# Cross-attention and FFN kernel: V and the last head's P are turned in a PSUM bank each, the projections share one bank

## The diff under test

The two PSUM banks of the projections become one, and the bank set free holds V's transposes, so that `t_bank` holds only the fourth head's P. The waits of `keys`, `values`, `fill` and `turn` follow the new owners: a projection now waits until the one just before it has been read, a `turn` waits for the `turn` before it, a `fill` for the `fill` before it. The positions in a slot stand in tables of 32 ticks (one old step is two ticks). TensorE's turns move from steps 4, 6, 10, 11 to ticks 8, 14, 20, 24 (steps 4, 7, 10, 12), V's fills from steps 1, 8, 13, 15 to ticks 2, 6, 10, 14 (steps 1, 3, 5, 7); the copies on ScalarE and VectorE move with them. Scores, P·V, projections, exponentials and the DMA of P stay within a tick or so of where they were, apart from their order inside a step.

```diff
-        p_bank = [ps(f"a_p{i}", [P, 512]) for i in range(2)]
+        p_bank = ps("a_p", [P, 512])
+        v_bank = ps("a_v", [P, 512])
         t_bank = ps("a_t", [P, 512])
...
-        V_FILL_AT = {1: 0, 8: 1, 13: 2, 15: 3}
-        T_FILL_AT = {4: 0, 6: 1, 10: 2, 11: 3}
-        PROJ_AT = {1: 0, 5: 1, 9: 2, 13: 3}
...
+        SCORES_AT = [2 * i for i in range(HPG * NCH)]
+        WEIGHTED_AT = [19 + 2 * j for j in range(KTILES)]
+        PROJECT_AT = [3, 11, 19, 27]
+        TURN_AT = [8, 14, 20, 24]
+        TURN_V_AT = [2, 6, 10, 14]
+
+        HIGH_AT = [a - 5 for a in WEIGHTED_AT]
+        EXPS_AT = [8 * u + 10 + 2 * part for u in range(HPG) for part in range(2)]
+        COPY_AT = [a + 2 for a in TURN_AT]
+        V_HIGH_AT = [a + 2 for a in TURN_V_AT]
+        V_COPY_AT = [22, 30, 6, 14]
+        K_HIGH_AT = [28, 28, 32, 32]
+        ROWS_COPY_AT = [24]
+
+        READ_AT = [4 * r + 4 for r in range(SPAIRS)]
+        HALVE_AT = [14, 22, 30]
+        K_TURN_AT = [22, 30, 6, 14]
+        K_LOW_AT = [30, 30, 34, 34]
+        V_LOW_AT = [a + 4 for a in TURN_V_AT]
+        NORMALISE_AT = [46]
+        SUM_AT, INVERT_AT, ROWS_TURN_AT = [16], [18], [20]
+
+        LOW_AT = [a - 4 for a in WEIGHTED_AT]
+        K_SUM_AT = [24, 32, 8, 16]
+        SPLIT_AT = [8]
+
+        STORE_P_AT = [17, 24, 31]
+        TURN_P_AT = [4, 5, 8, 12]
...
             def high(n, j):
                     act.wait_ge(pT_in[group], 16 * (n + 1))
-                    act.wait_ge(t_read, n * PGROUPS + group + 1)
+                    act.wait_ge(t_read, n * PGROUPS + group + 1 + READ_CREDIT)
...
             def keys(h, c, refilled=None):
-                if c >= 2:
-                    pe.wait_ge(k_mul, h * NCH + c - 1)
+                if c >= 1:
+                    pe.wait_ge(k_mul, h * NCH + c)
                 else:
-                    after(pe, vT_done, (h - 1) * NCH + c + 3)
-                project(wk_hl, p_bank[c % 2], start, width)
+                    after(pe, vT_done, h * NCH)
+                project(wk_hl, p_bank, start, width)
 
             def values(h, c):
-                if c < 2:
-                    pe.wait_ge(k_mul, h * NCH + c + 3)
+                if c == 0:
+                    pe.wait_ge(k_mul, (h + 1) * NCH)
                 else:
-                    pe.wait_ge(vT_done, h * NCH + c - 1)
-                project(wv_hl, p_bank[c % 2], start, width)
+                    pe.wait_ge(vT_done, h * NCH + c)
+                project(wv_hl, p_bank, start, width)
...
             def fill(h, i):
-                if i == 3:
-                    pe.wait_ge(v_lo, h * VFILLS + i)
-                else:
-                    after(pe, t_read, 2 * h * PGROUPS + (0, 2, 4)[i])
+                after(pe, v_lo, h * VFILLS + i)
...
-                    last = pe.transpose(t_bank[0:rows, (v % 4) * P:(v % 4 + 1) * P], vT[:, v * P:v * P + rows], ident[:, :])
+                    last = pe.transpose(v_bank[0:rows, (v % 4) * P:(v % 4 + 1) * P], vT[:, v * P:v * P + rows], ident[:, :])
...
-            def turn(n, t, h, g):
-                if g in (1, 3) or (t == 1 and g == 2):
-                    pe.wait_ge(t_read, n * PGROUPS + g)
-                else:
-                    pe.wait_ge(v_lo, h * VFILLS + (VFILLS if t == 1 else 1 + g // 2))
+            def turn(n, g):
+                pe.wait_ge(t_read, n * PGROUPS + g + READ_CREDIT)
```

More of the change, by code:

```diff
@@ L41 @@
 SPAIRS = HPG * NCH // 2
-STEPS = HPG * NCH
+TICKS = 32
 PARTS = [(0, 0), (0, 1), (1, 0)]
@@ L405, in attention_stage, with homes @@
         PIECES = NCH * DC
-        HALF_STEP = STEPS // 2
-        TAIL_J = 7
-        PV_FIRST = STEPS - TAIL_J
-        V_FILL_AT = {1: 0, 8: 1, 13: 2, 15: 3}
-        T_FILL_AT = {4: 0, 6: 1, 10: 2, 11: 3}
-        PROJ_AT = {1: 0, 5: 1, 9: 2, 13: 3}
[L417 to L431, removed]
+        HALF_SLOT = TICKS // 2
+        SCORES_AT = [2 * i for i in range(HPG * NCH)]
[22 more added lines that the diff above has]
+        TURN_P_AT = [4, 5, 8, 12]
+        STORE_O_AT = [47]
+        LOAD_Q_AT, LOAD_W_AT = [18], [16]
+        PIECE_AT = [22 + 3 * q for q in range(PIECES)]
+        def due(table, tick):
+            return [((at - tick) // TICKS, x) for x, at in enumerate(table) if at - tick in (0, TICKS)]
+        def homes(hs, t, left):
+            return [(hs, t, left), (hs, 0, left) if t == 1 else (hs - 1, 1, left + 1)]
         def there(index):
@@ L514, in turn_p, with slot @@
                     ).then_inc(pT_in[g], 16)
[L516 to L523, removed]
-                        load_mask(nb, 1)
[L525 to L534, removed]
+            def slot(hs, t, ticks, left, b=0, g=0, nb=0, ng=0, wg=0, refill=None, base=0, masks=False):
+                home = homes(hs, t, left)
+                for tick in ticks:
+                    for back, group in due(TURN_P_AT, tick):
+                        h, th, rest = home[back]
+                        if there(2 * h + th) and rest >= 0:
+                            turn_p(2 * h + th, th, group)
+                    for back, u in due(STORE_P_AT, tick):
+                        h, th, rest = home[back]
+                        if there(2 * h + th + 1) and rest >= th:
+                            store_p(2 * h + th + 1, 1 - th, u)
+                    for back, _ in due(STORE_O_AT, tick):
+                        h, th, rest = home[back]
+                        if there(2 * h + th):
+                            store_o(b, g, th, 2 * h + th)
+                    if tick == 2 and masks and t == 1:
+                        sp.wait_ge(s_read, (2 * hs + 2) * SPAIRS + READ_CREDIT)
+                        load_mask(nb, 1)
+                    if tick in LOAD_W_AT and left >= 2:
                         if t == 0:
@@ L540, in slot @@
                             load_w(wv, wg)
-                    if i == 8 and masks and t == 0:
-                        sp.wait_ge(s_read, (n + 1) * SPAIRS + READ_CREDIT)
+                    if tick == HALF_SLOT and masks and t == 0:
+                        sp.wait_ge(s_read, (2 * hs + 1) * SPAIRS + READ_CREDIT)
                         load_mask(nb, 0)
-                    if i == 8 and refill is not None and base == 0:
+                    if tick in LOAD_Q_AT and left >= 1 and there(2 * hs + t):
+                        sp.wait_ge(s_filled, (2 * hs + t + 1) * SPAIRS)
+                        load_q(nb, ng, t)
+                    if refill is not None and base == 0 and tick == HALF_SLOT:
                         sp.wait_ge(even_lo, b * (PIECES // 2) + CTX_CREDIT)
@@ L548, in slot @@
                             load_ctx(refill, q)
[L549 to L553, removed]
                     if refill is not None:
                         for q in range(CTX_SLOTS, PIECES):
-                            if PIECE_AT[q - CTX_SLOTS] + 1 == base + i:
+                            if PIECE_AT[q - CTX_SLOTS] + 2 == base + tick:
                                 sp.wait_ge([even_lo, odd_lo][q % 2], b * (PIECES // 2) + (q - CTX_SLOTS) // 2 + 1 + CTX_CREDIT)
@@ L572, in prologue @@
                 load_w(wk, 1)
-                slot(-1, 1, range(STEPS), 2, wg=1)
-                slot(0, 0, range(HALF_STEP), 2)
+                slot(-1, 1, range(TICKS), 2, wg=1)
+                slot(0, 0, range(HALF_SLOT), 2)
             def head(b, g, hg, kind):
@@ L625, in low, with slot @@
                                    in1=pT_hl[0:rows, j % RING, 0, :].bitcast(F32), op=ALU.subtract).then_inc(p_lo, 1)
[L627 to L634, removed]
+            def slot(hs, t, ticks, left, b=0, refill=None, base=0):
+                home = homes(hs, t, left)
+                for tick in ticks:
+                    for back, j in due(LOW_AT, tick):
+                        h, th, rest = home[back]
+                        if there(2 * h + th) and rest >= 0:
+                            low(2 * h + th, j)
+                    for back, c in due(K_SUM_AT, tick):
+                        h, th, rest = home[back]
+                        if th == (1 if c < 2 else 0) and rest >= 1 + th and there(2 * h + th + 1):
+                            keys_sum(h + 1 + th, c)
+                    if tick in SPLIT_AT and t == 0 and left >= 1:
                         split(wv_hl, wv_hi, wv_lo, hs + 1, 2 * hs + 4, (hs + 1) * 2 * NCH)
-                    if i == 4 and t == 1 and left >= 2:
+                    if tick in SPLIT_AT and t == 1 and left >= 2:
                         split(wk_hl, wk_hi, wk_lo, hs + 2, 2 * hs + 5, (hs + 1) * 2 * NCH + NCH)
[L638 to L643, removed]
                     if refill is not None:
                         for q in range(0, PIECES, 2):
-                            if PIECE_AT[q] == base + i:
+                            if PIECE_AT[q] == base + tick:
                                 context(b, q)
@@ L740, in values @@
                 after(act, v_filled, (h - 1) * VFILLS + c + 1)
[L741 to L777, removed]
@@ new lines, in values, with slot @@
```

(167 more changed lines are left out.)

51 lines of the change are left out of this document (26 added, 25 removed).

## What the kernel has to compute

```python
x = x + xattn(layernorm(x), ctx, ctx, mask, wq, wk, wv, wo)      # x 4x256x512, ctx 4x1601x512
x = x + ffn(layernorm(x), gate, kernel, bias, lora...)
def xattn(query, key, value, mask, wq, wk, wv, wo):              # 32 query heads, 8 key/value heads, 128 wide
    q, k, v = split_heads(query @ wq), repeat(key @ wk), repeat(value @ wv)
    q, k = rope(q), rope(k)
    attn = softmax(q @ k.T / sqrt(128) + mask)                   # over 1601 keys
    return (attn @ v) @ wo
```

## Baseline

| | |
|---|---|
| median of 3 runs | 2649.4 us |
| the profiled execution: time / span | 2651.08 / 2649.3 us |
| TensorE busy in the span | 2357.8 us (89%) |
| ScalarE (ACT) / VectorE (DVE) / GpSimd (POOL) busy | 1749.6 (66%) / 1689.6 (64%) / 1693.6 us (64%) |
| mean granted TensorE clock | 0.98 |
| 16 DMA engines, mean busy share of queue 1 | 64.2% |

### Its profile

One profiled execution on the slowest core, in us unless ns is written; L12 is line 12 of the kernel. 1 busy time (PEld: TensorE's weight loads), 2 busy tenths in 40 slices (PEclk: granted clock), 3 DMA queues, 4 the chain that ended last, 5 costly groups with the idle time before them and its releaser, 6 DMA issues. The chain is left out here.

```text
span 2649.3 us, 42424 instructions
## 1 busy us (share of the span) xinstructions
PE 2357.8 (89%) x11728; PEld 2057.4 (78%) x11728; DVE 1689.6 (64%) x2877; ACT 1749.6 (66%) x3039; POOL 1693.6 (64%) x1240
## 2 busy tenths in 40 slices
PE   7886899989888999998889999988999999968999
PEld 6775788878777888887778888877888888856886
DVE  8997666666766666667756666677666666643334
ACT  5664677777766777777767777777777777763221
POOL 5774477777776777777767777777777777661002
PEclk9998999999999999999999999999999999989999
DMA  5455566666776666667866666678766666676410
GB/s 203 179 218 204 155 195 192 190 192 192 204 213 171 193 193 190 191 192 206 218 176 187 190 193 188 192 208 220 189 192 191 190 192 189 183 204 237 154 64 32
DMA packets 776414, 494.26 MB, mean 187 GB/s; under 512 B 656352, under 2 KB 705504, under 8 KB 776320
## 3 DMA queue, kind: packets, MB, share of 16 engines
q1 hardware_dynamic: 776320, 493.13, 64.2%
HBM read 113.48 MB, written 216.01 MB: 124 GB/s over the span
## 5 line engine op out<-in xcount | busy, mean ns | idle before, releaser
L624 POOL TENSOR_TENSOR a_pT_hl<-a_pT,a_pT_hl 128x512 fp32r<-128x512 f32 (+1 forms) x832 | 1241.9, 1506 | 568.4 <-ACT a_pT_hl L707 565.3
L1013 PE MATMUL a_s<-a_kT_hl,a_qT_hl 128*128 128x402 f32 (+1 forms) x3072 | 748.8, 361 | 18.3 <-DVE a_kT_hl L867 9.7
L1052 PE MATMUL a_o<-a_pT_hl,a_v_hl 128*128 128x512 f32 (+1 forms) x2496 | 731.2, 402 | 19.3 <-POOL a_pT_hl L624 19.1
L707 ACT ACTIVATE a_pT_hl<-a_pT 128x512 fp32r<-128x512 f32 (+1 forms) x832 | 513.4, 625 | 303.3 <-PE a_o L1052 255.9
L826 DVE CUSTOM_DVE_ANT_0 probs<-a_s,a_mask 128x804 f32<-128x804 f32 (+1 forms) x512 | 505.2, 987 | 280.8 <-PE a_s L1013 254.3
L682 ACT ACTIVATE probs<-probs,a_neg_max 128x804 f32<-128x804 f32 (+1 forms) x512 | 489.9, 957 | 244.8 <-DVE a_neg_max L831 244.8
L1013 PEld LDWEIGHTS a_s<-a_kT_hl,a_qT_hl 128*128 128x128 f32 x3072 | 546.8, 192 | 76.7 <-issue 41.6
L1052 PEld LDWEIGHTS a_o<-a_pT_hl,a_v_hl 128*128 128x128 f32 (+1 forms) x2496 | 468.1, 191 | 71.7 <-POOL a_pT_hl L624 24.0
L838 DVE COPY a_halves<-probs 128x3208 uint16<-128x3208 uint16 x128 | 260.3, 2034 | 138.5 <-ACT probs L682 137.3
L975 PE MATMUL a_p<-a_ctxT_hl,a_wk_hl 128*128 128x402 f32 (+1 forms) x1536 | 302.9, 346 | 16.6 <-DVE a_ctxT_hl L947 15.9
L975 PE MATMUL a_p<-a_ctxT_hl,a_wv_hl 128*128 128x402 f32 (+1 forms) x1536 | 303.6, 347 | 5.6 <-POOL a_wv_hl L605 5.6
(11 more groups left out here) (110 smaller groups left out, 2234.5 us busy)
## 6 DMA issues: line engine op xcount, KB each, us to landing
p_scratch<-a_halves SPq DMA_DIRECT2D x192, 832.0 KB, 4.0
a_qT_hl<-q_scratch SPq DMA_DIRECT2D x64, 512.0 KB, 5.7
q_scratch<-q_out SPq DMA_DIRECT2D x7, 4096.0 KB, 12.7
o_scratch<-a_oT SPq DMA_DIRECT2D x64, 256.0 KB, 2.4
p_o_raw<-o_scratch SPq DMA_DIRECT2D x8, 2048.0 KB, 11.1
q_w_raw<-in_L_xattn_wq SPq DMA_DIRECT2D x8, 1024.0 KB, 14.7
w_raw<-in_L_xattn_wk SPq DMA_DIRECT2D x32, 256.0 KB, 3.1
w_raw<-in_L_xattn_wv SPq DMA_DIRECT2D x32, 256.0 KB, 3.1
```

The source lines that it names most:

```text
L624: pool.tensor_tensor(out=pT_hl[0:rows, j % RING, 1, :], in0=pT[0:rows, j, :], in1=pT_hl[0:rows, j % RING, 0, :].bitcast(F32), op=ALU.subtr ...
L707: act.activation(pT_hl[0:rows, j % RING, 0, :], pT[0:rows, j, :], ACT.Copy).then_inc(p_hi, 1)
L1013: last = pe.matmul(s_bank[i // 2 % 2][:, i % 2, 0:width], qT_hl[:, t, a, u * P:(u + 1) * P], kT_hl[:, b, start:start + width], start=p == ...
L1052: last = pe.matmul(o_bank[:, :], v_hl[0:rows, a, j, :], pT_hl[0:rows, j % RING, b, :], start=j == 0 and p == 0, stop=j == KTILES - 1 and p ...
```

## Expected

TensorE was taken to bound the attention stage; its bank waits, 8.1% of some 2100 us, gave at most 170 us, two thirds kept: 2649 - 110 = 2539 us. Predicted 2540 us, 2475 to 2620 us in 8 of 10 cases.

## Measured

Run time went down by 4.7%.

The kernel takes 2524.6 us (median of 4 runs, 2515.32 to 2526.56) against 2649.5 us before on the same chip: ratio 0.9526, 95% interval 0.9498 to 0.9554. That is 125 us, or 4.7%, less. The profiled execution has a span of 2521.2 us (before 2649.3); its mean granted clock is 0.98, as before.

A forecast was written before the change was run, and what follows sets the result against it.

The forecast's parts named there:

- TensorE bounds the attention stage: Attention stage, some 2100 of the 2649 us: TensorE sets the time; other engines' long waits hang on it or lie in slack.
- the waits for the transposes' bank: TensorE in the 670 us read: 54.6 us of waits for the bank where P and V are turned, 8.1%.
- at most 170: Attention stage: the 8.1% of bank waits, spread over some 2100 us, as the upper limit of the gain in us.
- the ring of three tiles of P: Steps without turns or projections: GpSimd's low part (1.51 us) outlasts TensorE's step (1.25 us), so this ring takes back some gain.
- two thirds of 170 us: Whole kernel: the part of the gain expected to be kept, 110 us, giving 2539 us.
- the last turn, still two steps behind the one before it: End of P's turns: ScalarE's copy queues behind a high part waiting for P·V, so some gain comes back; no separate size.
- A turn no longer stands behind V's hand-over: Shared transposes' bank: turns stop waiting for V's turn, high part and low part; part of the at most 170 us.
- one of two causes: Transposes' bank waits: V's three-stage hand-over, and the closest turns one step apart, now two or more; together at most 170 us.
- The single projection bank adds little: Projections: next one four steps away, readers about one and a half steps behind, so little added wait; no figure.
- Its rival: Projection bank and new step order delay 256 projections 1 us each, GpSimd's chain takes back the rest: about 2670 us; slower 0.08.

## Review

### Why the prediction was right, and where its reasons were not

**The main cause.** The gain comes from where TensorE's transposes, with their copies, stand in the slot. With the new banks and every transpose at its old step the kernel takes 2657.7 us, 8 us more than before (2649.8 us on that chip). From there the second turn of P and its copy one step later give 2609.7 us (-48.1), the last turn one step later 2549.4 us (-60.3), and V's transposes in the first half of the slot 2524.6 us (-24.8). So 108 of the 133 us between the banks alone and the change belong to two numbers of one table. The last turn shows it most plainly: put back by one step in the finished change it costs 77.5 us, and TensorE's wait for ScalarE's copy goes from 1.8 to 79.2 us.

**TensorE bounds the attention stage, and the waits for the transposes' bank are what can be won: right.** They were 178.3 us in the trace of before and are 30.5 us after, 148 us less; the forecast had at most 170.

**A part comes back through the ring of three tiles of P that GpSimd's low part fills: right in place and near in size, the reason only in part.** The forecast kept two thirds of 170 us and gave back about 60; the ring's waits rose by 45 us, from 19.1 to 64.1. The reason given was that a low part, at 1.51 us on average, is slower than a bare step of TensorE at 1.25 us. Its median in the middle of the trace of before is 1.29 us, hardly above the step; of the 146 that took over 1.5 us there, 112 ran beside VectorE's copy of P's halves. Matched in time in the trace, 46 of the 64.1 us end with a low part beside such a copy, against 5 of the 19.1 us before. The forecast also expected the last turn, still two steps behind the one before it, to wait for its bank; TensorE's whole wait for that copy is 1.8 us.

**The time, 2540 us forecast and 2524.6 measured: 125 us less, for 110.** The two large terms leave 103 us (148 - 45). The rest has terms that the forecast did not have: 11 us more at the merged projection bank, 17 us less in smaller waits, 14 us less busy time of TensorE, and 5 us in no row. That the sum came so near is in part luck.

**"A turn no longer stands behind V's hand-over" as one of two causes: real, but spent on what paid for it.** The 39.0 us of those waits go with the split banks. Merging the projections' banks alone cost 35.5 us; splitting V and P on top of it, with the new order inside a step, took back 27.6 us. The two together come to the 8 us more of the banks alone.

**"The single projection bank adds little": wrong where it was put alone.** It rested on distances in steps (readers one and a half behind, the next projection four). With one projection bank and nothing else changed the kernel of before takes 2685.3 us, 35.5 us more, of which TensorE waits 33.2 us for ScalarE's copy of a projection, once a head. The distance in the program was four steps, but the copy stood in ScalarE's order behind the copy of P's second turn, for which ScalarE itself waited, and behind the 2.87 us in which ScalarE splits another head's P into halves. In the finished change the bank costs little (2.0 us for this wait, 9.6 us for VectorE's reads). That is owed to the second turn's move: made alone, with the banks split, it takes the wait from 30.0 to 3.8 us. The forecast was right there by a cancellation that it did not see. Its rival, 1 us more for each of 256 projections, does not add up to its 2670 us either, since 256 us would have been added; the wait was 1 us, but for one projection of eight.

**Not foreseen at all: the second turn's place.** With the shared banks, moving only the last turn in the odd slots brought 9 us, though 38.7 us of waits went; moving the second turn as well brought 50 us (2601.2 us). With the last turn alone moved, the ring's waits had risen by 17.4 us and TensorE's busy time by 8.0 us; with both moved, the ring's waits are 15.4 us, less than the 19.1 us of before, and ScalarE's 26.9 us of waiting for the second turn are 0.2 us.

**What stays open.** How much the even slots could win with the shared bank was not tried; there both kinds of transposes would have to share it. Whether the second turn or its copy has to move was not parted, nor the split of V and P from the new order inside a step. Why V's transposes in the first half bring 24.8 us is told only by the rows: 22.1 us less of waits for V's bank and 26.9 us more in the ring do not make it up. Why TensorE's busy time differs by up to 14 us between kernels with the same matmuls is not known; the profile models the ends of matmuls.

### What to carry to other kernels

A wait for a buffer can be cured by a second buffer or by distance; try the distance first, because here one step more between two uses of the same bank was worth 77.5 us, while the second bank, paid for with a bank of the projections, left the kernel 8 us slower. When a wait disappears and the time hardly moves, look at the in-order streams next to it: an instruction that waits in front of a long one (here a copy before 2.87 us of halves) makes everything behind it late. Moving the turn and its copy behind the long one brought 39 us in half of the slots with the old banks, and 48 us with the new ones. Before a double buffer is given up, find what its reader stands behind in its own engine's program, not how many steps away the next writer is.

### What the runs showed of the hardware

GpSimd's low part of a tile takes 1.29 us as a rule and up to 2.9 us when VectorE's copy of the halves runs beside it, and that copy is stretched too. In the kernel before, between 300 and 2150 us, 167 low parts overlap such a copy and have a median of 2.46 us; the 558 others have 1.29 us, and 34 of them are above 1.5 us (up to 2.31), so the copy is not alone in it. The instruction lists of the kernel before, 300 to 2150 us (durations in ns: shortest, median, longest), and a place in its timeline where two low parts meet the copy and take 3.71 us in place of 2.6:

```profile
L624 POOL TENSOR_TENSOR a_pT_hl<-a_pT,a_pT_hl x726: 1257/1293/2898, 299.3 to 2144.8; 128x512 fp32r<-128x512 f32 x168, 65x512 fp32r<-65x512 f32 x14
```

```profile
L838 DVE COPY a_halves<-probs x112: 1814/1879/2919, 301.9 to 2136.4; 128x3208 uint16<-128x3208 uint16 x112
```

```profile
1414.59 1.88 DVE L838 COPY a_halves<-probs 128x3208 uint16<-128x3208 uint16 x1 [2.13 <-ACT probs L682]
...
1415.16 3.71 POOL L624 TENSOR_TENSOR a_pT_hl<-a_pT,a_pT_hl 128x512 fp32r<-128x512 f32 x2 [0.37 <-ACT a_pT_hl L707]
```

The Trainium skill, page "SBUF — State Buffer", section "SBUF: two separate sides", says that these two engines share a pair of ports, and that GpSimd and a VectorE instruction that is in a two-port mode or has two inputs in SBUF lock each other out of it: whichever starts first has it for its whole instruction. No run shows in which mode this copy ran. The trace agrees as far as it goes: the longest records exceed the medians by 1.6 us (GpSimd) and 1.0 us (VectorE), each no more than one instruction of the other (1.88 and 1.29 us). No run here took the copy away, so it is not shown as the cause.
